# Warming products at the head of a softmax stage, value products in twos, 31 and 32 rows of a head

## The edit

In the sigmoid stage the slots of a pair are taken in another order (a wide one beside a narrow one), and the values of two slots are issued after the scores of two slots, with a lag of 4. In the softmax stage, after the router's logits are copied out of their bank, TensorE multiplies `emb_all` by itself 24 times into that bank, and twice more after each scores step of the ramp; nothing reads those results. Products over a head's rows take 31 and 32 rows where they took 24 and 25: the query tile is cleared first, its row of maxima moves to row 31, and the rows between are zero.

```diff
@@ sigmoid_attention
-    HELD, LAG = 9, 3
+    HELD, LAG = 9, 4
+    UPPER, LOWER = (0, 7, 1, 6, 2, 5, 3, 4), (0, 3, 1, 2)
...
-            return (pair, 1, i) if i < NB else (pair, 0, i - NB)
+            return (pair, 1, UPPER[i]) if i < NB else (pair, 0, LOWER[i - NB])
...
-                                            start=(kt == 0), stop=(kt == 4 * x + 2 * c + 1))
+                                            start=(kt == 0), stop=(kt == (4 if x else 1 + c)))
...
-                if n >= HELD:
+                if n >= HELD and n % 2 == 1:
                     while valued <= n - LAG:
                         values(valued)
                         valued += 1
@@ softmax_attention
-    MROW = K3
+    KEYROWS = 31
+    MROW = KEYROWS
...
-            sp.wait_ge(ones_ready, 2)
+            sp.wait_ge(ones_ready, 3)
...
-                to = rows(pair, hd, K3)
+                to = rows(pair, hd, KEYROWS)
                 pe.matmul(rel_bank(r)[:, 0:BAND], qs[to, home(pair), j * P:(j + 1) * P], emb_all[to, :],
...
-                            to = rows(pair, hd, K3)
+                            to = rows(pair, hd, KEYROWS)
...
-                            to = rows(pair, hd, K3 + 1)
+                            to = rows(pair, hd, KEYROWS + 1)
...
             ins.then_inc(logits_ready, 1)
+            pe.wait_ge(logits_saved, 1)
+
+            def warm(count):
+                for _ in range(count):
+                    pe.matmul(acc[:, 0:BAND], emb_all[:, 0:P], emb_all[:], start=True, stop=True)
+
+            warm(24)
             valued = 0
             for n in slots:
...
                 if 0 <= m < SLOTS:
                     scores(m)
+                    if n < 0:
+                        warm(2)
...
+            dve.memset(f32(qs[:]), 0.0).then_inc(ones_ready, 1)
             dve.memset(f32(kb[:]), 1.0).then_inc(ones_ready, 1)
```

## The program it belongs to

```python
def _L0_attn_ref(x, bv_q, bv_k, bv_v):          # B 2, T 1024, H 16, HD 8
    x_h = x.reshape(B, T, H, HD)
    Q, K, V = x_h * jnp.sign(bv_q), x_h * jnp.sign(bv_k), x_h * jnp.sign(bv_v)
    scores = jnp.einsum('bqhd,bkhd->bhqk', Q, K) * SCALE
    attn = jnp.where(causal, jax.nn.sigmoid(scores * 4.0), 0.0)
    return jnp.einsum('bhqk,bkhd->bqhd', attn, V).reshape(B, T, D)

def _L1_attn_ref(x, pos_emb_k, Wq, Wk, Wv, Wproj):
    ...
    att_rel_pos = jnp.einsum('bhsd,pd->bhsp', q, pos_emb_k)
    att_idxs = jnp.clip(ar[None, :] - ar[:, None], -r, r - 1) % P
    att_pos = att_rel_pos[:, :, ar[:, None], att_idxs]
    attn_val = jnp.einsum('bhqd,bhkd->bhqk', q, k)
    att = jax.nn.softmax((attn_val + att_pos) * attn_scale, axis=-1)
    y = jnp.einsum('bhqk,bhkd->bqhd', att, v)
    return y.transpose(0, 2, 1, 3).reshape(B, S, E) @ Wproj.T

x = x + _L0_attn_ref(xn, ...) + _L0_ffn_ref(xn, ...)      # xn = layernorm(x), and again below
x = x + _L1_attn_ref(xn, ...) + _L1_ffn_ref(xn, ...)
```

## Baseline

| what | value |
|---|---|
| median of 3 runs | 1256.85 us (1256.82 to 1257.79) |
| profiled execution, its own time | 1257.0 us |
| its span in the trace | 1255.2 us |
| mean granted TensorE clock | 0.929 |
| PE, DVE, ACT, POOL busy | 1065.5, 739.5, 747.6, 551.5 us |

### One profiled run, no edit

How to read it: one execution, slowest core, us unless ns; L and a number is a source line. 1 busy time by engine, 2 the same in 40 slices (tenths; PEclk the granted TensorE clock), 3 DMA queues, 4 the chain that set the end, 5 groups by cost and what they waited for, 6 DMA issues and landing times. The chain is left out here.

```text
span 1255.2 us, 22357 instructions
## 1 busy us (share of the span) xinstructions
PE 1065.5 (85%) x7844; PEld 648.8 (52%) x7844; DVE 739.5 (59%) x1644; ACT 747.6 (60%) x1121; POOL 551.5 (44%) x744
## 2 busy tenths in 40 slices
PE   2499999569999664999999999999999248999997
PEld 2333333247777452455455545545555136778785
DVE  6123221057877625678878787777773035776766
ACT  1378888355555312677777777777776145555553
POOL 1146565366555312133444344333223258656564
PEclk9999999779999855799999899999999679999999
DMA  5511110353365329688888788888770174434343
GB/s 148 201 51 43 41 45 20 99 158 116 116 181 183 111 95 303 196 248 241 241 238 239 221 248 228 248 232 254 222 217 8 51 219 144 112 116 123 116 122 94
DMA packets 148348, 197.42 MB, mean 157 GB/s; under 512 B 34553, under 2 KB 115546, under 8 KB 148186
## 3 DMA queue, kind: packets, MB, share of 16 engines
q1 hardware_dynamic: 127084, 184.98, 47.3%
q0 software_dynamic: 21152, 11.01, 5.2%
HBM read 123.00 MB, written 72.74 MB: 156 GB/s over the span
## 5 line engine op out<-in xcount | busy, mean ns | idle before, releaser
L873 ACT ACTIVATE a_probs<-a_duo 128x1024 f32<-128x1024 f32 x256 | 261.7, 1025 | 83.0 <-PE a_duo L806 82.1
L1277 POOL TENSOR_TENSOR f_hid_lo<-f_hid,f_hid_hi 128x512 fp32r<-128x512 f32 (+1 forms) x168 | 216.7, 1292 | 142.1 <-ACT f_hid_hi L1249 142.1
L720 POOL DMA_DIRECT2D scr_y1c<-a_y x256 | 126.7, 504 | 260.2 <-DVE a_y L900 247.9
L924 DVE TENSOR_REDUCE a_part<-a_duo 128x2 f32<-128x1024 f32 (+3 forms) x256 | 215.7, 855 | 16.2 <-PE a_duo L781 14.6
L917 DVE CUSTOM_DVE_ANT_0 a_band_sum<-a_duo,a_rel_raw 128x256 f32<-128x256 f32 (+2 forms) x320 | 131.4, 448 | 91.7 <-PE a_duo L781 64.7
L532 ACT ACTIVATE a_probs<-a_duo 128x1024 f32<-128x1024 f32 x192 | 147.8, 814 | 34.5 <-PE a_duo L490 32.9
L869 ACT ACTIVATE a_rel<-a_rel_ps 128x384 f32<-128x384 f32 x246 | 120.4, 489 | 58.5 <-PE a_rel_ps L768 45.0
L821 PE MATMUL a_acc_ps<-a_probs,a_v 128*32 128x256 f32 x2048 | 148.2, 397 | 0.1
L768 PE MATMUL a_rel_ps<-emb_all,a_q 24*128 24x384 f32 x247 | 114.6, 464 | 25.6 <-ACT a_rel L869 10.3
L1403 DVE TENSOR_TENSOR f_hid<-f_u,f_share 128x512 f32<-128x512 f32 (+1 forms) x168 | 116.3, 692 | 29.1 <-POOL f_hid_lo L1277 7.4
L479 POOL TENSOR_TENSOR a_probs<-a_probs,const 128x256 f32<-128x256 f32 x128 | 95.3, 765 | 85.2 <-ACT a_probs L532 85.1
(11 more groups left out here) (210 smaller groups left out, 1945.4 us busy)
## 6 DMA issues: line engine op xcount, KB each, us to landing
scr_rel<-a_rel SPq DMA_DIRECT2D x128, 384.0 KB, 3.6
a_rel_raw<-scr_rel SPq DMA_DIRECT2D x128, 384.0 KB, 4.4
f_share<-scr_cw SPq DMA_DIRECT2D x144, 128.0 KB, 3.0
f_share<-scr_cw SPq DMA_DIRECT2D x44, 256.0 KB, 3.2
f_raw<-in_w SPq DMA_DIRECT2D x33, 192.0 KB, 3.4
scr_y1c<-a_y POOLq DMA_DIRECT2D x256, 8.0 KB, 3.6
f_share<-scr_cw SPq DMA_DIRECT2D x20, 192.0 KB, 2.9
f_share<-scr_cw SPq DMA_DIRECT2D x16, 224.0 KB, 3.0
```

The lines of the kernel that those rows point to most:

```text
L720: pool.dma_start(scr["y1c"][w, b, head, :, at:at + QUARTER], ys[32 * (2 * hd + c) + HD * w:32 * (2 * hd + c) + HD * (w + 1), h % 2, :]).th ...
L873: act.activation(probs[:, n % KEPT, :], bank_pair("t", n)[:], ACT.Exp, scale=SCALE).then_inc(exp_done, 1)
L924: ins = dve.tensor_reduce(part[:, h % 2, x, :, j % 4], both[:, :, lo * P:hi * P], AX.X, ALU.max, negate=True)
L1277: pool.tensor_tensor(hid_lo[0:m, n % 4, :], hid[0:m, n % 2, :], f32(hid_hi[0:m, n % 4, :]), ALU.subtract).then_inc(lo_ready, 1)
```

## Expected

TensorE was taken to bound the sigmoid stage, then ScalarE, allowing some 25 us at most. From 1256.9 us, 17 us for the sigmoid stage and 2 us for the softmax head gave 1238 us, range 1228 to 1251.

## On the chip

The edit saved 1.7% of the run time.

The changed kernel takes 1236.4 us (median of 4 runs, 1234.3 to 1240.15) against 1257.32 us for the kernel before in the same comparison (4 runs, 1256.82 to 1259.44): ratio 0.9834, 95% interval 0.9807 to 0.9861, so 20.9 us less. Measured beside the experiments, the kernel before took 1255.77 to 1265.49 us (one slow run is left out), so the experiments are compared with the changed kernel by their own times and by their traces.

What follows compares the result with a forecast made beforehand.

Steps and rivals of the forecast that it cites:

- 17 us from the sigmoid stage: Sigmoid stage: products in twos take 17 us out, less than the bound of some 25 us because ScalarE keeps gaps.
- fewer turns of TensorE between scores and values in the sigmoid stage: Sigmoid stage, TensorE: 96 of 192 turns to scores fall away at 0.19 us each, 18 us; turns to values come on top.
- The bound that takes over: Sigmoid stage: ScalarE becomes the bound, busy 147.8 us with 192 sigmoids and idle 34.5 us ahead of them.
- The bound of some 25 us: Sigmoid stage: the most that can come out once ScalarE is the bound, some 25 us.
- a few gaps: Sigmoid stage: pairs with unequal widths leave ScalarE some idle time, so 17 us are counted.
- The 24 products cost 7.4 us of TensorE's time and delay the offsets by some 5 us: Softmax head: 24 added products at 0.31 us each, clock 0.50, hold TensorE 7.4 us; transfers hide part of the delay.
- 2 us of net gain at the head: Head of the softmax stage: the added products raise the clock and bring 2 us net after the delay of the offsets.
- if the clock is up afterwards: Softmax stage, 510 to 520 us: with the clock risen, this stretch, busy 9.50 of 10 us at 0.50, shrinks by up to 4.75 us.
- The case that the forecast named for a slower kernel: ScalarE waits as before; 24 products delay transfers by 7.4 us, clock falling again: 1264 us; chance of slower 0.08.
- The rows of a head, 0 us: Products over a head's rows: added rows change no column count, 0 us, perhaps a little through the clock dips.

## Looking back

### Why the prediction was right, and where its terms missed

The forecast was 1238 us in a range of 1228 to 1251 us, by 17 us from the sigmoid stage and 2 us from the head of the softmax stage; 1236.4 us were measured.

**Main cause: fewer turns of TensorE between scores and values in the sigmoid stage.** Right. TensorE pays 0.19 us whenever it turns to score products and 0.14 us whenever it turns to value products, and issuing both in twos takes half of these turns away: the stage ended 22.9 us earlier, where the spans of the two traces lie 22.7 us apart and the medians 20.9 us. The forecast took a turn to scores as 0.19 us. Two groups in a row, one of each width, then took 0.49 us where they had taken 0.68 us apart, 0.19 us less, and two groups of values 1.00 us where they had taken 1.14 us. With values issued singly again and all else of the change kept, the kernel took 1257.05 us, and a pair of heads 10.79 us instead of 9.31 us. With the new sigmoid stage alone it took 1233.0 us. The Trainium skill, TensorEngine Tiling (Array Packing), section Key Properties, says "Changing tiling mode (not just tile) drains the TensorE". The scores here use 24 rows of a strip by 128 columns and the values 128 rows by 32 columns, so each turn should be such a change; the trace agrees, with 0.19 and 0.14 us a turn, though no run here separates the drain from the rest of a turn.

**The bound that takes over.** Right in kind: ScalarE. It now does the 12 sigmoids of a pair in 8.88 us and waits 0.43 us. The bound of some 25 us was drawn too low: it took ScalarE's 147.8 us as fixed, but without gaps the 16 pairs would take 16 x 8.88 = 142 us, and from 10.81 to 8.88 us a pair some 31 us could be had (an estimate from these rows). GpSimd's causal products kept up, as forecast: the value products waited 2.1 us for them in all, before 8.9 us.

**17 us from the sigmoid stage.** Mis-sized: the stage ended 22.9 us earlier in the trace. The term that was off is that pairs of unequal widths would leave ScalarE "a few gaps", for which the sum was cut back from the bound of 25 us and the price of the turns to values was left out. The turns to values are worth 0.14 us each, so TensorE was freed of about 32 us by estimate, and the gaps came to 0.43 us a pair, some 7 us over the stage. The pairing of wide and narrow slots, which the forecast held responsible for the gaps, makes no difference: with the old order a pair took 9.29 us and the kernel 1234.0 us.

**The 24 products cost 7.4 us of TensorE's time and delay the offsets by some 5 us.** Near the mark in number, only in part for the reason given. They took 6.8 us (443.17 to 449.95, with a granted clock of 0.90 from 448 us on), and the first offset product started 7.7 us after the last logits product instead of 2.5 us, 5.1 us later. Without the added products, but with the other parts, it still started 4.7 us after it: 2.2 us come from the cleared query tile, which holds back the loads that the offsets wait for, and only 2.9 us from the products. That the two add up to the forecast is luck. Nor was the delay hidden behind the transfers in the sum: the first exponential came 6.1 us later, 47.7 us after the logits instead of 41.6 us, and without the added products it was 43.3 us.

**2 us of net gain at the head.** This step failed, at "if the clock is up afterwards". The clock was up at 450 us and down again at 456 us, after TensorE had begun a wait of 6.67 us for offsets held up by writes to DRAM, with the transfers at a share of 1.00 to 1.08. The ramp ran at 0.50 as before, and with two added products a step of it took 1.66 us instead of 1.26 us. From the last logits to the last exponential it came to 507.3 us against 507.6 us: no gain, though the kernel before had two dips of its clock and this execution none. In that execution the clock rose 9.6 us after the first exponential instead of 13.0 us, but with values issued singly, and the same softmax stage, it rose after 12.6 us; so an earlier rise is not a steady return of the products. The case that the forecast named for a slower kernel was that ScalarE waits as long as before and that the added products delay the transfers with the clock falling again; its second half came true, its first did not, as ScalarE's idle time fell from 34.5 to 19.6 us.

**The rows of a head, 0 us.** Nothing in the times speaks against it, but the forecast left out what clearing the query tile costs: 2.2 us at the first offset product, of which at most 1.0 us is left at the first exponential (43.3 us against 42.3 us with the sigmoid part alone, where two kernels with the same softmax stage already differ by 0.7 us). Whether the rows matter for the dips of the clock stays open.

The two missed sizes lie on opposite sides, 17 for 22.9 us and 2 for about 0 us, so it is luck that the total came out closer than its terms; the single runs of the change also spread over 5.9 us, the two longer ones at a lower mean granted clock (0.921 and 0.920 against 0.938 and 0.936).

### What to carry to other kernels

Where TensorE goes back and forth between two kinds of small products, compare the time from start to start of a wide and of a narrow group: what does not scale with the columns holds the price of a turn (0.19 us here), and issuing each kind in twos halves the turns. Then look at the next engine's busy time in that stage, since it says how much of the freed time can be used. Before adding products to raise the clock, look at how long TensorE will idle after them: here a wait of 6.67 us followed, and the clock was down again before the work they were meant for. A cleared tile is not free, either, when loads wait for it.

### What was not expected of the hardware

The granted clock rose at very different distances from the first exponential though TensorE was about equally busy ahead of it: 9.6 us after it with the whole change (7.48 of 8 us busy from 490 to 498 us), 12.8 us with the sigmoid stage alone (7.50 of 8 us in the same stretch), 24.9 us without the added products (there after 11.00 of 11 us busy at 0.50). The same softmax stage in three kernels gave 9.6, 10.2 and 12.6 us. What decides it stays open.
